# Out-degrees of a four-layer graph network: counted from edge one-hots on TensorE, or summed from the count blocks in the first SAGE layer

## The chip, the cores and the metric

One core of a Trainium2 chip runs the whole program. The metric is the device time of one execution in microseconds (us), the median of several runs. The kernel before takes 6470.04 us (median of 3 runs, 6466.65 to 6471.73).

## The reference, cut to what matters

6250 nodes with 256 features, 106250 edges (`src`, `dst`; sorted by `dst`), 64 attributes on each edge. Four graph layers follow one another, each with a residual and a layer norm: an attention layer, three SAGE layers between two products, a two-way convolution, a last convolution. The change concerns the number of edges that leave each node, and the dot products of the edge attributes.

```python
edge_index = jnp.stack([src, dst])
x = _layernorm(x + _L0_gnn_ref(x, edge_attr_64, W, A, src, dst))   # logits add e_feat @ a_e for each edge
x = _layernorm(x + _L1_gnn_ref(x, ..., edge_index))
...
# inside _L1_gnn_ref: its dst is edge_index[0], so the degree counts src
deg = segment_sum(ones_like(dst), dst, n)
deg = maximum(deg, 1.0)[:, None]
for l in range(3):
    agg = segment_sum(h[src], dst, n) / deg
    h = relu(agg @ W_agg[l] + h @ W_self[l] + b_hid[l])
```

## The kernel before, in words

Nodes are padded to 49 tiles of 128 (`NT`). The stages run one after another, with a barrier of all engines between them; semaphores belong to a stage.

**Edge stage (`edges`, from L154).** It computes for each edge the dot product of its 64 attributes with a row of `A` (`logit_e`), counts the out-degrees (`deg_src`), and derives `mean_src = 1 / max(deg_src, 1)`. Edges come in 104 groups of 1024 (128 partitions x 8 edges), four groups to a "quad": 25 whole quads, one of three groups, and a last group of its own (`at_last`). SyncE loads a quad's attributes (1 MB) into one of four buffers `at`; from the fifth on, `load` waits until the multiplication of the quad four before is done. GpSimd multiplies (L320, `prod`, two buffers), VectorE sums each 64 (L253, `dots`). Between two such sums VectorE builds for each group two sets of one-hot rows from the source number: 8 x 128 columns for its low seven bits (L262, `hot`) and 8 x 49 for its tile (L267, `tile_hot`). TensorE multiplies the two, eight matmuls a group, into one PSUM tile `p_deg` (L343): entry (low, tile) is the degree. VectorE also copies the source and target numbers into the records `rec` (L279). SyncE's queue is in order: a_row, quad 0, the ids (six transfers), the other quads, the three-group one (L232, after a wait for `multiplied` to reach 22), the last group (L235, L238), the records (L242), and `src_row` and `key_row` (L245), then a wait until these are stored.

**Count blocks.** Later stages build in HBM a matrix of edge counts: `d1[p]` holds for the pair `p` of node tiles (2 x 128 columns) the counts of edges between each of the 6272 nodes (49 tiles of 128 rows) and these columns, in bf16. Its column sums are the out-degrees.

**SAGE layers (`layer`, L1515, three times; helper `Wide`, L2111).** For each of 25 pairs `p` of tiles (the last has one tile), the sum over neighbours is 49 x 2 matmuls of a 128x128 count block with the 512 columns of `two` (`h` in two fp32r halves). The blocks of a pair come in six chunks of seven tiles (`slot`, a ring of three) and one chunk of "spares" (seven tiles, or more where counts are large; a loop whose trips are read from `flags`, here one). ScalarE widens bf16 chunks to fp32r (`la_wide`, L2198, two pieces a chunk, four pieces of buffer; spares L2216), TensorE multiplies them (L2264, spares L2247 after the first chunk, in pair 0 after the fifth). `Wide.free` makes SyncE wait, before it loads a chunk into a slot, until the chunk there is widened.

The work behind a pair is done during the next pair: ScalarE copies `own` (L1669) and the sums scaled by `mean_src` into `agg` (L1670, `evict`), VectorE adds the second half (L1594, `add_half`), TensorE turns `agg` and `own` (L1733, L1735) ahead of its matmuls of tiles 11 and 13 and multiplies by the weights (L1754) ahead of tiles 16 and 19, VectorE adds the bias and takes the maximum with zero (L1602, L1604, `finish_value`). Every one of these orders is written out by hand. At the start of a layer VectorE makes `two` from `h` in seven steps of two instructions (L2223, L2225, `halve`); pair 0's matmuls wait for these steps, and its spares for all seven.

`deg_src` is read again by `degree_factors` between the first and the second SAGE layer.

Of the kernel before, what the change touches and what calls it, by code (L numbers as in the profile page):

```python
# [13 lines left out]
P = 128  # L14
# [51 lines left out]
def static(t):  # L66
    return isinstance(t, int)
# [21 lines left out]
class Kernel:  # L89
# [64 lines left out]
    def edges(self):  # L154
# [11 lines left out]
        with ExitStack() as c:  # L166
# [7 lines left out]
            src_lo = sb("src_lo", [P, NG, J], BF16)  # L174
            src_hi = sb("src_hi", [P, NG, J], BF16)
            ramp_i = sb("ramp_i", [P, P], I32)
            ramp = sb("ramp", [P, P], BF16)
# [4 lines left out]
            hot = sb("hot", [P, 2, J, P], BF16)  # L182
            part = hot[:, :, :, :].rearrange("p q j c -> p (q j c)").bitcast(I32)[:, 0:NG * J].rearrange("p (g j) -> p g j", j=J)
            tile_hot = sb("tile_hot", [P, 2, J, NT], BF16)
            most = sb("most", [P, NT], FP32)
            p_deg = c.enter_context(nc.psum_tensor("p_deg", [P, 512], FP32))
# [4 lines left out]
            numbered, cut, codes = sem("numbered"), sem("cut"), sem("codes")  # L191
            hot_ready, tile_ready, counted, kept = sem("hot_ready"), sem("tile_ready"), sem("counted"), sem("kept")
# [56 lines left out]
            def _(dve):  # L249
                def dots(i, b, groups, to):  # L250
                    dve.wait_ge(multiplied, i + 1)
                    dve.sem_inc(turns, 1)
                    dve.tensor_reduce(to.rearrange("p g j -> p (g j)"), prod[:, b, 0:groups * J, :], AX.X, ALU.add  # L253
                                      ).then_inc(summed, 1)

                def hots(i):
                    for k in range(QG):
                        g = i * QG + k
                        if not static(g) or g >= 2:
                            dve.wait_ge(counted, g - 1)  # L260
                            dve.sem_inc(turns, 1)
                        dve.tensor_tensor(hot[:, k % 2, :, :],  # L262
                                          src_lo[:, bass.ds(g, 1), :].rearrange("p g (j a) -> p (g j) a", a=1)
                                          .to_broadcast([P, J, P]),
                                          ramp[:, :].rearrange("p (a c) -> p a c", a=1).to_broadcast([P, J, P]),
                                          ALU.is_equal).then_inc(hot_ready, 1)
                        dve.tensor_tensor(tile_hot[:, k % 2, :, :],  # L267
                                          src_hi[:, bass.ds(g, 1), :].rearrange("p g (j a) -> p (g j) a", a=1)
                                          .to_broadcast([P, J, NT]),
                                          ramp[:, 0:NT].rearrange("p (a c) -> p a c", a=1).to_broadcast([P, J, NT]),  # L270
                                          ALU.is_equal).then_inc(tile_ready, 1)

                dve.memset(ids[:, :, NG - 1, :], PAD_NODE).then_inc(padded, 1)
                dots(0, 0, QG, logit_e[:, 0:QG, :])
                dve.wait_ge(numbered, 1)
                dve.tensor_copy(ramp[:, :], ramp_i[:, :]).then_inc(codes, 1)
                dve.wait_ge(loaded, 16 * n_loads)
                for w in range(2):
                    dve.tensor_copy(rec[:, :, :, w], ids[:, w, :, :]).then_inc(packed, 1)  # L279
                dve.tensor_scalar(part[:, :, :], ids[:, 0, :, :], P.bit_length() - 1, None, ALU.logical_shift_right  # L280
                                  ).then_inc(cut, 1)
                dve.wait_ge(cut, 1)
                dve.tensor_copy(src_hi[:, :, :], part[:, :, :]).then_inc(codes, 1)
                dve.wait_ge(codes, 2)
                dve.tensor_scalar(part[:, :, :], ids[:, 0, :, :], P - 1, None, ALU.bitwise_and).then_inc(cut, 1)
                dve.wait_ge(cut, 2)
                dve.tensor_copy(src_lo[:, :, :], part[:, :, :]).then_inc(codes, 1)
                dve.wait_ge(codes, 3)

                def body(i, q, r):  # L290
                    if not static(i) or i >= 1:
                        dots(i, q % 2, QG, logit_e[:, bass.ds(i * QG, QG), :])
                        hots(i - 1)

                over_quads(dve, body)
                hots(whole_quads - 1)
                dots(whole_quads, whole_quads % 2, left, logit_e[:, whole_quads * QG:NG - 1, :])
                dots(whole_quads + 1, (whole_quads + 1) % 2, 1, logit_e[:, NG - 1:NG, :])
                hots(whole_quads)
                dve.wait_ge(counted, NG)  # L300
                dve.tensor_copy(self.deg_src[:, :], p_deg[:, 0:NT]).then_inc(kept, 1)
                dve.wait_ge(kept, 1)
                dve.tensor_scalar(most[:, :], self.deg_src[:, :], 1.0, None, ALU.max).then_inc(kept, 1)
                dve.wait_ge(kept, 2)
# [2300 lines left out]
```

## Time and profile before

| | us |
|---|---|
| median of 3 runs | 6470.04 |
| the profiled execution, its own time | 6471.97 |
| its span in the profile | 6470.4 |
| busy: TensorE matmul | 5405.1 (84%) |
| busy: TensorE weight loads | 4053.1 (63%) |
| busy: VectorE | 2818.2 (44%) |
| busy: ScalarE | 2853.4 (44%) |
| busy: GpSimd | 1272.0 (20%) |

Times in the rows are in us from the start of the span, unless marked ns. Engines: PE is TensorE's matmul, PEld its weight load, DVE VectorE, ACT ScalarE, POOL GpSimd, SPq the queue on which SyncE issues transfers. "L262" is a line of the kernel, "out<-in" its tiles, and "[7.6 <-DVE x L253]" says that the engine sat idle for 7.6 us until that instruction released it. Busy time averages over stages that have different limits, so the views by stretch of time matter more here.

### The profile page before, as it was taken

The page shows a single profiled execution, that of the slowest core. Times are in us where ns is not written, and L with a number is a line of the kernel's source. Part 1 is how long each engine was busy: PE and PEld are TensorE (multiplying, and loading weights), DVE is VectorE, ACT ScalarE, POOL GpSimd, SP SyncE. Part 2 cuts the span into 40 slices and gives each one's busy share as a digit, 9 for nine tenths or more (in the row PEclk, how much of TensorE's full clock was granted, in tenths as well). Part 3 has the DMA queues.
Part 4 walks back from the last instruction along what each step waited for, and adds up shares of the span by engine and source line. Part 5 has one row for each costly group of instructions (what it writes and reads, how often), then busy time and mean ns, then how long its engine had stood idle before and what let it go on. Part 6 is the DMA issues. An engine that isn't in the chain of part 4 may idle for free. (4 is left out here: it accounts for less than half of the span.)

```text
span 6470.4 us, 104595 instructions
## 1 busy us (share of the span) xinstructions
PE 5405.1 (84%) x28907; PEld 4053.1 (63%) x28908; DVE 2818.2 (44%) x7749; ACT 2853.4 (44%) x4051; POOL 1272.0 (20%) x1171
## 2 busy tenths in 40 slices
PE   1155777777568888869998999899997999998999
PEld 0134655656445555558886888788886566666887
DVE  7965666666659999930002000222222222223111
ACT  0024555555426777735554555445554000003655
POOL 5607777777300000000000000000000000000010
PEclk9998999998789999989999999999998999998999
DMA  5314444444214555543333333333333566664554
GB/s 145 80 46 131 140 135 136 140 137 138 75 45 170 199 196 190 192 121 119 119 119 105 120 120 121 115 112 119 117 118 94 182 198 199 205 197 135 169 169 141
DMA packets 723545, 891.16 MB, mean 138 GB/s; under 512 B 239127, under 2 KB 568323, under 8 KB 717170
## 3 DMA queue, kind: packets, MB, share of 16 engines
q1 hardware_dynamic: 669394, 740.52, 36.8%
q0 software_dynamic: 54048, 149.34, 7.9%
q8 instruction: 56, 0.92, 0.1%
q14 instruction: 47, 0.39, 0.0%
HBM read 697.58 MB, written 192.05 MB: 137 GB/s over the span
## 5 line engine op out<-in xcount | busy, mean ns | idle before, releaser
L2264 PE MATMUL la_sums<-two,la_wide 128*128 128x512 f32 x6174 | 1566.4, 402 | 41.0 <-ACT la_wide L2198 41.0
L2264 PEld LDWEIGHTS la_sums<-two,la_wide 128*128 128x128 f32 x6174 | 1145.7, 189 | 267.7 <-issue 42.1
L2198 ACT ACTIVATE la_wide<-la_slot 128x896 fp32r<-128x896 bf16 x882 | 782.1, 943 | 503.9 <-PE la_sums L2264 414.8
L501 POOL DMA_INDIRECT at_rows<-tab_z,at_rec x832 | 898.6, 1080 | 455.2 <-issue 381.0
L1331 PE MATMUL fi_sums<-fi_comp,fi_hot 128*128 128x400 bf16 x3136 | 599.4, 334 | 98.0 <-DVE fi_comp L1279 95.5
L1279 DVE TENSOR_SCALAR fi_comp<-fi_ramp,fi_vt 128x800 bf16<-128x800 f16 x1568 | 661.7, 422 | 0.0
L694 PE MATMUL at_sums<-at_rows,at_w_e 128*128 128x257 f32 x2432 | 613.5, 409 | 41.2 <-ACT at_w_e L655 41.2
L694 PEld LDWEIGHTS at_sums<-at_rows,at_w_e 128*128 128x128 f32 x2432 | 482.9, 204 | 149.1 <-issue 79.1
L2280 PE MATMUL gg_sums<-two_g,gg_wide 128*128 128x512 f32 x2058 | 481.1, 392 | 19.8 <-ACT gg_wide L2198 15.3
L1331 PEld LDWEIGHTS fi_sums<-fi_comp,fi_hot 128*128 128x128 bf16 x3136 | 281.4, 98 | 344.5 <-DVE fi_comp L1279 174.8
L1303 ACT ACTIVATE fi_s<-fi_sums 128x800 bf16<-128x800 f32 x392 | 333.2, 850 | 328.3 <-PE fi_sums L1331 328.3
L2280 PEld LDWEIGHTS gg_sums<-two_g,gg_wide 128*128 128x128 f32 x2058 | 389.7, 190 | 103.3 <-issue 15.8
L1278 DVE TENSOR_SCALAR fi_hot<-fi_ramp,fi_vt 128x128 bf16<-128x128 f16 x1568 | 389.5, 248 | 11.2 <-PE fi_sums L1331 1.4
L2198 ACT ACTIVATE gg_wide<-gg_slot 128x896 fp32r<-128x896 bf16 x294 | 279.5, 952 | 236.1 <-PE gg_sums L2280 219.3
L2396 PE MATMUL fb_sums<-parts,fb_slot 128*128 128x384 bf16 x2058 | 357.2, 330 | 29.3 <-DVE parts L1910 29.3
L687 PE MATMUL at_w_turned<-ident,at_w 128*128 128x128 f32 x1216 | 191.1, 308 | 218.5 <-ACT at_w L651 215.6
L2421 PE MATMUL fb_sums<-parts,fb_slot 128*128 128x384 bf16 x2058 | 354.4, 326 | 0.0
L1677 ACT ACTIVATE la_xT<-la_pT 128x512 f32<-128x512 f32 (+1 forms) x245 | 125.1, 511 | 482.2 <-PE la_pT L1735 310.4
L1573 POOL DMA_DIRECT2D la_xt<-x_d x49 | 26.7, 546 | 1570.5 <-POOLq L1021 1414.1
L641 ACT ACTIVATE at_shifted<-at_logit,a_dst 128x1024 f32<-128x1024 f32 x152 | 174.5, 1148 | 355.9 <-DVE at_tmax L576 338.8
L1602 DVE TENSOR_TENSOR room<-la_pY,bias 128x256 f32 (+1 forms) x98 | 41.6, 424 | 651.9 <-PE la_pY L1754 651.9
L1594 DVE SCALAR_TENSOR_TENSOR la_agg<-la_sums,mean_src,la_agg 128x256 f32<-128x256 f32 x147 | 71.2, 484 | 580.1 <-ACT la_agg L1670 580.1
(299 smaller groups left out, 7185.6 us busy)
## 6 DMA issues: line engine op xcount, KB each, us to landing
la_slot<-d SPq DMA_DIRECT2D x432, 256.0 KB
la_slot<-d SPq DMA_DIRECT2D x432, 192.0 KB
d<-fi_s SPq DMA_DIRECT2D x49, 1568.0 KB, 6.0
d<-fi_t SPq DMA_DIRECT2D x49, 1536.0 KB, 6.0
fb_slot<-d SPq DMA_DIRECT2D x294, 224.0 KB
gg_slot<-d SPq DMA_DIRECT2D x294, 224.0 KB
at_keys<-key_row SPq DMA_DIRECT2D x104, 512.0 KB, 4.0
fb_slot<-d SPq DMA_DIRECT2D x144, 256.0 KB
```

Of the source, the lines that this page charges most:

```text
L501: pool.indirect_dma_start(out=rows[:, s, j, :], out_offset=None, in_=table, in_offset=bass.IndirectOffsetOnAxis(ap=rec[:, s, j, 0:1], axis=0),
L687: last = nc.tensor.transpose(w_turned[:, j, :], w[:, j, :], self.ident[:, :])
L694: last = nc.tensor.matmul(sums[:, bass.ds(sl * 512, F + 1)], w_e[:, j, :], rows[:, s, j, 0:F + 1], start=(j == 0), stop=(j == J - 1))
L1278: dve.tensor_scalar(hot[:, j % 2, i, :], ramp[:, 0:P], vt[:, q, 1, i, j:j + 1], None, ALU.is_equal)
L1279: last = dve.tensor_scalar(comp[:, j % 2, i, :], ramp[:, :], vt[:, q, 0, i, j:j + 1], None, ALU.is_equal)
L1303: act.activation(s16[:, q, :, j * RB:(j + 1) * RB].rearrange("p (u s) c -> p u s c", u=2), sums[:, j % 2, :, 0:SW // 2].rearrange("p u (s ...
L1331: last = nc.tensor.matmul(sums[:, j % 2, u, 0:SW // 2], hot[:, j % 2, i, :], comp[:, j % 2, i, u * SW // 2:(u + 1) * SW // 2], start=(i == ...
L2198: act.activation(self.wide[:, k % HALVES, :, :], a, ACT.Copy).then_inc(self.widened, 1)
L2264: last = self.nc.tensor.matmul(sums[o], self.wide[:, (s * m + o) % HALVES, v, :], two[:, t, :, :].rearrange("p k f -> p (k f)"), start=(t ...
L2280: last = self.nc.tensor.matmul(out, self.wide[:, k % HALVES, v, :], two[:, t, :, :].rearrange("p k f -> p (k f)"), start=(t == 0), stop=(t ...
L2396: last = self.nc.tensor.matmul(sums[o][:, 0:hi - lo], self.slot[:, s, t % 7, o * P:(o + 1) * P], now[:, t, lo:hi], start=(t == 0 and i == ...
L2421: last = self.nc.tensor.matmul(sums[o][:, 0:hi - lo], self.halves(s)[:, u, :], now[:, t, lo:hi], start=(t == 0 and i == 0), stop=(t == NT ...
```

## The change

Degrees are no longer counted in the edge stage. There the one-hots, the matmuls into `p_deg` and the degree arithmetic go, the multiplication of attributes moves from GpSimd to VectorE (`prod` made and summed by one engine), and the copies into `rec` move to ScalarE. In SAGE layer 0 VectorE sums each chunk of count blocks over its seven tiles (`tally`: a reduction with the tile as innermost axis, 512 bytes apart, 256 results), joins it to a running total, and a matmul with a column pair of ones sums over partitions at the end of the pair. VectorE then takes the degree and its reciprocal (`take_degree`), and ScalarE's scaled eviction waits for it. A slot can be loaded again only when its chunk is widened and tallied. The halving steps of layer 0 are interleaved with the tallies of pair 0; in the other layers nothing changes.

```diff
@@ edges
-                def dots(i, b, groups, to):
...
+                def dots(i, b, groups, values, to):
+                    n = groups * J
+                    if not static(i) or i >= 2:
+                        dve.wait_ge(summed, i - 1)
+                        dve.sem_inc(turns, 1)
+                    dve.tensor_tensor(prod[:, b, 0:n, :], values, a_row[:, :, :].to_broadcast([P, n, E_DIM]), ALU.mult
+                                      ).then_inc(multiplied, 1)
                     dve.wait_ge(multiplied, i + 1)
                     dve.sem_inc(turns, 1)
-                    dve.tensor_reduce(to.rearrange("p g j -> p (g j)"), prod[:, b, 0:groups * J, :], AX.X, ALU.add
-                                      ).then_inc(summed, 1)
+                    dve.tensor_reduce(to.rearrange("p g j -> p (g j)"), prod[:, b, 0:n, :], AX.X, ALU.add).then_inc(summed, 1)
...
+            @block.scalar
+            def _(act):
+                act.wait_ge(loaded, 16 * n_loads)
                 for w in range(2):
+                    act.activation(rec[:, :, :, w], ids[:, w, :, :], ACT.Copy).then_inc(packed, 1)
...
-                pool.iota(ramp_i[:, :], pattern=[[1, P]], base=0, channel_multiplier=0).then_inc(numbered, 1)
-                pool.wait_ge(a_in, 16)
...
-            @block.tensor
-            def _(pe):
@@ layer, VectorE
+                def tally(p, q, s):
+                    m = len(members(p))
+                    dve.wait_ge(wide.came[s % SLOT3], p * 64 + (s // SLOT3) * 32 + 32)
+                    dve.sem_inc(tally_turns, 1)
+                    a = wide.slot[:, s % SLOT3, :, 0:m * P].rearrange("p t c -> p c t")
+                    if s == 0:
+                        if not static(p) or p >= 2:
+                            dve.wait_ge(counted, p - 1)
+                            dve.sem_inc(tally_turns, 1)
+                        dve.tensor_reduce(total[:, q, 0:m * P], a, AX.X, ALU.add).then_inc(wide.tallied, 1)
+                        dve.wait_ge(wide.tallied, p * (SLOTS - 1) + 1)
+                        dve.sem_inc(tally_turns, 1)
+                    else:
+                        n = dve.snap(shares)
+                        dve.tensor_reduce(share[:, 0:m * P], a, AX.X, ALU.add).then_inc(wide.tallied, 1)
+                        dve.wait_ge(wide.tallied, p * (SLOTS - 1) + s + 1)
+                        join(q, m, n)
+                def join(q, m, n):
+                    dve.sem_inc(tally_turns, 1)
+                    dve.wait_ge(joined, n + 1)
+                    dve.sem_inc(tally_turns, 1)
+                    dve.tensor_tensor(total[:, q, 0:m * P], total[:, q, 0:m * P], share[:, 0:m * P], ALU.add).then_inc(joined, 1)
+                    dve.wait_ge(joined, n + 2)
+                    dve.sem_inc(tally_turns, 1)
+                    dve.reg_add(shares, shares, 1)
...
+                def take_degree(p):
+                    m = len(members(p))
+                    at = bass.ds(p * 2, m)
+                    dve.wait_ge(counted, p + 1)
+                    dve.sem_inc(tally_turns, 1)
+                    dve.tensor_copy(self.deg_src[:, at], pD[:, 0:m, 0]).then_inc(degree_kept, 1)
+                    dve.wait_ge(degree_kept, p * 2 + 1)
+                    dve.sem_inc(tally_turns, 1)
+                    dve.tensor_scalar(most[:, 0:m], self.deg_src[:, at], 1.0, None, ALU.max).then_inc(degree_kept, 1)
+                    dve.wait_ge(degree_kept, p * 2 + 2)
+                    dve.sem_inc(tally_turns, 1)
+                    dve.reciprocal(self.mean_src[:, at], most[:, 0:m]).then_inc(meant, 1)
+                def counting_body(p, q, u):
+                    late = wide.spares_after(p)
+                    if not static(p) or p >= 1:
+                        take_degree(p - 1)
+                        tally(p, q, 0)
+                        tally_spares(p, q)
+                        for o in range(2):
+                            add_half(p - 1, 1 - q, o)
+                        tally(p, q, 1)
+                        tally(p, q, 2)
+                        for o in range(2):
+                            finish_value(p - 1, o)
+                        for s in (3, 4, 5):
+                            tally(p, q, s)
+                    else:
+                        for s in range(SLOTS):
+                            wide.halve(dve, h, two, (s,))
+                            if 1 <= s <= 5:
+                                tally(p, q, s - 1)
+                        tally_spares(p, q)
+                        tally(p, q, 5)
+                    end_tally(p)
@@ layer, ScalarE, evict
                         act.activation(own[:, o, :], of(n), ACT.Copy).then_inc(own_kept, 1)
+                        if first:
+                            act.wait_ge(meant, p + 1)
+                            act.sem_inc(act_turns, 1)
@@ layer, TensorE, behind the matmuls of a pair
+                    if first:
+                        if not static(p) or p >= 1:
+                            pe.wait_ge(degree_kept, p * 2 - 1)
+                        pe.wait_ge(totals, p + 1)
+                        for o in members(p):
+                            last = nc.tensor.matmul(pD[:, o, :], total[:, q, o * P:(o + 1) * P], ones[:, :], start=True, stop=True)
+                        last.then_inc(counted, 1)
@@ Wide.free
+        if self.tallied and (s >= SLOT3 or not static(p) or p >= 1):
+            sp.sem_inc(self.sp_turns, 1)
+            sp.wait_ge(self.tallied, p * (SLOTS - 1) + s - (SLOT3 - 1))
```

`tally_spares` reduces the spares into `share` in the same way, in the loop of `flags` trips, and joins them; `end_tally` raises `totals`, on which the two matmuls with the ones wait. All of `total`, `share` and `ones` are fp32.

## Rows read from the trace of the kernel before

**Rows 1.** The page's second part: busy tenths of forty slices (161.8 us each), VectorE

```profile
DVE  7965666666659999930002000222222222223111
```

**Rows 2.** Windows, edge stage and steady first layer: window, its us, busy of each engine, clock

```profile
24.90:355.80 330.90, 51.17 (x832) 40.17 (x832) 305.17 (x246) 0.00 (x0) 209.10 (x29) 1.00 0.39 90
2850.00:3480.00 630.00, 629.67 (x2871) 520.12 (x2869) 56.76 (x142) 340.33 (x443) 0.00 (x0) 1.00 0.39 116
```

**Rows 3.** Groups by line and shape, edge stage: busy us, mean ns of one | idle

```profile
L262 DVE TENSOR_TENSOR hot<-src_lo,ramp 128x1024 bf16<-128x1024 bf16 x104 | 151.2, 1454 | 0.0
...
L253 DVE TENSOR_REDUCE logit_e<-prod 128x2048 f32 x20 | 45.4, 2272 | 0.0
...
L253 DVE TENSOR_REDUCE logit_e<-prod 128x8 f32<-128x512 f32 x1 | 0.7, 665 | 0.0
```

**Rows 4.** Timeline of the edge stage, VectorE and GpSimd: start us, us, instruction

```profile
95.86 16.07 POOL L320 TENSOR_TENSOR prod<-at,a_row 128x2048 f32<-128x2048 f32 x2 [7.63 <-DVE logit_e L253]
...
100.44 1.21 DVE L262 TENSOR_TENSOR hot<-src_lo,ramp 128x1024 bf16<-128x1024 bf16 x1
...
104.25 3.33 DVE L262 TENSOR_TENSOR hot<-src_lo,ramp 128x1024 bf16<-128x1024 bf16 x1
```

**Rows 5.** Timeline, start of the edge stage

```profile
50.15 14.38 POOL L320 TENSOR_TENSOR prod<-at,a_row 128x2048 f32<-128x2048 f32 x3 [14.51 <-DMA at<-in_edge_attr_dram]
```

**Rows 6.** Timeline of SP's queue, end of the edge stage

```profile
277.86 0.38 SPq L232 DMA_DIRECT2D at<-in_edge_attr_dram  x1
...
297.78 9.26 SPq L245 DMA_DIRECT2D key_row<-ids  x1
```

**Rows 7.** What SyncE waited for, 275 to 356 us: us in total, times, longest

```profile
SPq L166 <- DMA key_row<-ids: 12.5, 1, 12.5
```

**Rows 8.** Timeline, last VectorE instruction of the edge stage

```profile
354.35 0.47 DVE L305 RECIPROCAL mean_src<-most 128x49 f32<-128x49 f32 x1
```

**Rows 9.** Timeline, start of the first layer

```profile
2836.86 2.02 DVE L2225 TENSOR_TENSOR two<-room,two 128x1792 fp32r<-128x1792 f32 x1
...
2839.33 5.46 PE L2247 MATMUL la_sums<-two,la_wide_spare 128*128 x14 [4.90 <-DVE two L2225]
...
2844.62 6.51 PE L2264 MATMUL la_sums<-two,la_wide 128*128 128x512 f32 x28
```

**Rows 10.** Timeline, one pair in the middle of the first layer

```profile
3008.52 0.42 ACT L1669 ACTIVATE la_own<-room 128x256 f32 x1
...
3009.44 0.49 DVE L1594 SCALAR_TENSOR_TENSOR la_agg<-la_sums,mean_src,la_agg 128x256 f32<-128x256 f32 x1 [10.46 <-ACT la_agg L1670]
...
3011.54 3.34 PE L2247 MATMUL la_sums<-two,la_wide_spare 128*128 x14
...
3016.53 0.38 PE L1733 MATMUL la_pT<-ident,la_agg 128*128 128x128 f32 x2
...
3016.89 1.18 PE L2264 MATMUL la_sums<-two,la_wide 128*128 128x512 f32 x4
...
3021.91 0.42 DVE L1602 TENSOR_TENSOR room<-la_pY,bias 128x256 f32 x1 [11.31 <-PE la_pY L1754]
...
3025.01 0.42 DVE L1602 TENSOR_TENSOR room<-la_pY,bias 128x256 f32 x1 [2.36 <-PE la_pY L1754]
...
3035.32 0.42 ACT L1669 ACTIVATE la_own<-room 128x256 f32 x1
```

**Rows 11.** Groups of VectorE over the whole run, small and strided instructions

```profile
L1613 DVE TENSOR_TENSOR la_xt<-la_xt,bias_out 128x256 f32<-128x256 f32 x49 | 20.6, 420 | 0.0
...
L2453 DVE BATCH_NORM_AGGREGATE la_mean_var<-la_stats 128x2 f32<-128x6 f32 x49 | 8.9, 182 | 7.2 <-DVE la_stats L2450 1.5
...
L935 DVE TENSOR_TENSOR s_apart<-halves 128x49 f32<-128x49 f32 x1 | 0.2, 245 | 0.0
...
L2529 DVE TENSOR_SCALAR room<-room 128x49 f32<-128x49 f32 x1 | 0.2, 213 | 1.2 <-PEq L420 1.2
L936 DVE TENSOR_TENSOR s_apart<-s_apart 128x49 f32<-128x49 f32 x1 | 0.2, 211 | 0.0
```

More of the change, by code:

```diff
@@ L282, in _ @@
[L282 to L293, printed above, removed]
@@ L304, in _, with body @@
-                dve.wait_ge(kept, 2)
-                dve.reciprocal(self.mean_src[:, :], most[:, :]).then_inc(kept, 1)
-                dve.wait_ge(kept, 3)
-                dve.wait_ge(summed, whole_quads + 2)
+                    dve.tensor_reduce(to.rearrange("p g j -> p (g j)"), prod[:, b, 0:n, :], AX.X, ALU.add).then_inc(summed, 1)
+                def body(i, q, r):
+                    dve.wait_ge(attr_in[q], r * 16 + 16)
+                    dve.sem_inc(turns, 1)
+                    dots(i, q % 2, QG, at[:, q, :, :].rearrange("p g (j d) -> p (g j) d", j=J), logit_e[:, bass.ds(i * QG, QG), :])
@@ L311, in _ @@
                 pool.memset(at_last[:, :, :], 0.0).then_inc(cleared, 1)
[L312 to L349 removed]
+                pool.wait_ge(cleared, 1)
     def ranges(self):
@@ L1524, in sem @@
                 return self.sem(c, f"la{l}_{nm}")
-            wide = Wide(self, c, f"la{l}", 2 * P)
+            first = l == 0
+            wide = Wide(self, c, f"la{l}", 2 * P, first)
             agg = sb("agg", [P, 2, F], FP32)
@@ L1535, in layer @@
             act_turns, raised, made = sem("act_turns"), sem("raised"), sem("made")
+            if first:
+                total = sb("total", [P, 2, 2 * P], FP32)
+                share = sb("share", [P, 2 * P], FP32)
+                ones = sb("ones", [P, 2], FP32)
+                most = sb("most", [P, 2], FP32)
+                pD = c.enter_context(nc.psum_tensor(f"la{l}_pD", [P, 2, 2], FP32))
+                shared, joined, totals, filled = sem("shared"), sem("joined"), sem("totals"), sem("filled")
+                counted, degree_kept, meant = sem("counted"), sem("degree_kept"), sem("meant")
+                tally_turns = sem("tally_turns")
             if final:
@@ L1641, in body @@
                                 finish_out(p - 1, 1 - q, u - 1 + q, o)
-                wide.halve(dve, h, two)
-                self.over_pairs(dve, body)
+                if first:
+                    dve.memset(ones[:, :], 1.0).then_inc(filled, 1)
+                    dve.wait_ge(filled, 1)
+                    self_trips = wide.trips(dve)
+                    shares = dve.alloc_register("la_dve_shares")
+                    spares = dve.alloc_register("la_dve_spares")
+                    dve.reg_mov(shares, 0)
+                    dve.reg_mov(spares, 0)
+                    dve.sem_inc(joined, 1)
@@ L1645, in _ @@
+                if first:
+                    self.over_pairs(dve, counting_body)
+                    take_degree(NP - 1)
+                else:
+                    wide.halve(dve, h, two, range(SLOTS))
+                    self.over_pairs(dve, body)
                 add_half(NP - 1, 0, 0)
@@ L2064, in body @@
                         tail(p - 1, 1 - q, u - 1 + q)
-                wide.halve(dve, g, two)
+                wide.halve(dve, g, two, range(SLOTS))
                 self.over_pairs(dve, body)
@@ L2111, with __init__ @@
 class Wide:
-    def __init__(self, k, c, name, width):
+    def __init__(self, k, c, name, width, tally=False):
         nc = k.nc
@@ L2217, in widen_spares, with halve @@
             act.reg_add(self.act_spares, self.act_spares, 1)
-    def halve(self, dve, h, two):
-        for s in range(SLOTS):
+    def halve(self, dve, h, two, those):
+        for s in those:
             own = slice(s * 7, s * 7 + 7)
```

106 lines of the change are left out of this document (34 added, 72 removed).

## The prediction

> **What bounds the kernel now.** I began with the slices: VectorE is busy for 7 and 9 tenths of the first two slices, where the edge stage lies, and for less than one tenth of the 19th to 21st, where the first SAGE layer lies [rows 1]. So the change takes work from where VectorE is full to where it is nearly idle. The windows say it exactly: in the edge stage, 24.90 to 355.80, VectorE is busy for 305.2 of 330.9 us and TensorE for 51; in the steady part of the first SAGE layer TensorE is busy for 629.7 of 630 us, VectorE for 57 [rows 2]. The edge stage is bound by VectorE, the layer by TensorE.
>
> The groups of the edge stage show what fills VectorE: the one-hot rows take 1454 ns each in the mean, 151 us in all [rows 3]. The timeline adds why: the same instruction takes 1.21 us, and 3.33 us while GpSimd multiplies. GpSimd, too, needs 16.07 us there for two multiplications [rows 4]. They slow each other.
>
> For the layer I read one pair. From one eviction to the next it takes 26.8 us (3008.52 to 3035.32); the pair's matmuls start 14 matmuls of 0.23 us ahead of the spares at 3011.54, thus at 3008.3 [rows 10]. Counted from there, TensorE wants `agg` at +8.2, hands the two products to VectorE at +13.6 and +16.7, and ends at +26.8.
>
> **Edge stage.** It removes 208 one-hot instructions, 832 matmuls and the degree arithmetic, and leaves on VectorE a product and a sum for each quad. The sum is 2.27 us. The slope between the 2048 and the 512 element sums is (2272 - 665) / 1536 = 1.046 ns an element [rows 3]. A VectorE product of two tensors takes 0.42 us for 256 elements [rows 11], so 0.42 + 1792 x 1.046 ns = 2.29 us for 2048. Between an instruction and one that waits for it across a semaphore increment lie 7.2 us / 49 = 0.15 us [rows 11]. One quad: 2.29 + 0.15 + 2.27 = 4.7 us.
>
> The second quad can't start before its attributes are there, at 50.15 as now [rows 5]; GpSimd's move doesn't alter that. VectorE would then be through at 50.15 + 24 x 4.7 + 3.7 (three groups) + 1.5 (last) = 168. But SyncE's queue ends later. SyncE passes its wait for the 22nd product at 277.86, issues `key_row` until 307.04 and waits 12.5 us more for it: 41.7 us in all [rows 6, 7]. This tail is hidden now, since VectorE works until 354.82 [rows 8]. After the change the 22nd product is done at 50.15 + 20 x 4.7 + 2.3 = 146.6, and the stage ends at 188.3. **Gain: 354.8 - 188.3 = 166.5 us.** The copies into the records, now ScalarE's, are hidden behind the attributes' loads; uncovered they would cost a few us once. GpSimd loses its multiplications and has nothing behind them. The attribute loads want 1 MB in 4.7 us; no row here prices them at that rate, and if each took 5.4 us the gain would be 16 us smaller.
>
> **One tally.** It reduces 7 x 256 bf16 elements, 512 bytes apart, to 256 sums; no row shows that instruction. At the slope above: 0.665 + 1280 x 1.046 ns = 2.0 us. Below, no row shows VectorE reducing faster than this, but a bf16 mode can't be excluded: 1.0 us. Above, the rows of 49 elements show strides: a tensor-tensor operation takes 211 ns on adjacent elements and 245 ns with both inputs strided, 0.69 ns more an element, which makes 1792 elements 1.24 us dearer, 3.24 us. A one-input instruction, strided in and out, takes 213 ns [rows 11]. The reduction has one input, so I stay with 2.0. Joining adds 0.42 for the sum and four passes of a wait and an increment, 0.15 each, and register instructions, which I put at 0.2: one joined tally 3.2 us, tally 0 2.3 us, spares with their loop 3.4 us.
>
> **A steady pair.** TensorE gets two fp32 matmuls of two columns. The four turns, with waits ahead of them, move it by 0.36 us (3016.53 to 3016.89) [rows 10]; two fp32 products with exposed weight loads should be like that or somewhat dearer: 0.5 us, between 0.25 and 1.0. The deadlines move with it: 8.7, 14.1, 17.2 and 27.3. VectorE's chain is: degree sums seen at +0.65 (0.5 and a handover), `take_degree` (three instructions of at most 0.18 with increments) until 1.7, tally 0 until 4.0, spares 7.4, the two `add_half` until 8.6 (the first at 8.0, wanted at 8.7: near), tallies 1 and 2 until 15.0, the first `finish_value` 15.8, the second not before 17.2, so 18.0, then three tallies: 27.6. TensorE's matmul with the ones waits for the last. Chain and TensorE are level: a pair takes about **27.7 us, 0.9 more, for 23 pairs 21 us**. ScalarE's eviction starts some 1.4 us later, behind it are the widenings of chunks 1 and 2, of which the first is wanted only after the spares. SyncE's queue: the first chunk of the next pair can now be loaded only after tally 3, at about +20; the layer moves 116 GB/s [rows 2], which makes 448 KB 3.9 us, and TensorE wants it at +27. Covered, though with less than before.
>
> **First and last pair.** In pair 0 five tallies go between the halving steps: 2.3 + 4 x 3.2 = 15.1 us, and 0.3 for the setup. TensorE already waits there for the last step, 4.90 us, until 2839.33 [rows 9], so nothing hides it: **+15.4 us**. The last pair has one tile, 49 matmuls, some 15 us of TensorE; VectorE's tallies halve only in part (2.1 us each). Its chain comes to about 20.4: +5, and +2 for the degree ahead of the last eviction: **+7 us**.
>
> Sum: -166.5 + 21 + 15.4 + 7 = -123. The profiled execution took 6471.97 us, 1.9 above the median of 6470.04; 6471.97 - 123 = 6349, and at the median's level 6347.
>
> **Rivals.**
> *The strided read costs.* With x us more for a tally's reduction, VectorE is behind from x = 0.4 on and a pair takes 25.7 + 7x. At x = 1.24 that is 34.4 us: +7.6 x 23 = 175; with pair 0 at 15.4 + 5 x 1.24 = 21.6 and the last pair at 7 + 4 = 11 the layer gives 207 us back, against 166.5: 6470 + 41 = 6511, slower. The turning point is x = 1.0, a reduction of 3.0 us. For it: the two-input strided row; against it: the one-input row, 213 ns [rows 11]. The Trainium skill (Advanced Engine Details and Errata, SBUF Cachelines) says that reads which come to a different 16-byte line each time pay a penalty; every element of a tally does. By that rule this rival would be the forecast. The one-input row speaks against it. I give it 0.11 with its full price, and 0.18 for a smaller one or dearer register instructions (x of 0.4 to 0.8: a pair 28.5 to 31.3 us, total 6368 to 6436).
>
> *The gain is not all seen.* Attribute loads or the SyncE tail take 16 us longer: 6363. Chance 0.08. At no change (within 13 us of 6470) the first rival would have to come out near x = 1.0 by accident: 0.03.
>
> *The layer hides it all.* If a reduction takes less than 1.9 us or increments less than I think, a pair is at 27.1 to 27.3, pair 0 at +12: 6325 to 6338. Chance 0.12.
>
> **Numbers.** Forecast 0.48, with 6332 to 6364 as its own range; the others as given. Likeliest 6347. The range takes in the cheap layer and most of the smaller strided price: 6318 to 6440. Over 0.2% (13 us, about what a measurement of this kernel can tell from no change) faster: 0.48 + 0.18 + 0.08 + 0.12 = 0.86; within: 0.03; slower: 0.11.
>
> **What would show it.** An edge stage that ends near 188 on SyncE's wait for `key_row`, with VectorE through 20 us earlier; products of 2.3 us on VectorE; reductions of 2.0 us in the layer (3.2 for the first rival); pairs of 27.7 us with TensorE waiting for the totals by some tenths; spares of pair 0 some 15 us later. I would be wrong if pairs took over 29 us, or if the edge stage still ran beyond 200.

## The result, and the profile after

The changed kernel takes 6575.25 us, the median of 4 runs (6566.29 to 6586.73), against 6470.89 us for the kernel before (4 runs, 6466.65 to 6476.44): a ratio of 1.0163, with an interval of 1.0150 to 1.0176. It is slower by 104 us, outside the forecast range. The profiled execution is the slowest of the four: it took 6586.73 us with a span of 6585.2 us, 114.8 us more than the span of before (6470.4); the two traces are compared on this footing.

The order of the views is that of the prediction. First VectorE's slices, from the page's second part; each is 164.6 us here:

```profile
DVE  6466666666699997777777100032222322123111
```

In place of the gap of the 19th to 21st slice [rows 1] the layer's slices, the 17th to 22nd, are all busy for seven tenths. Next the windows (the window, its us, busy time of TensorE, its weight loads, VectorE, ScalarE and GpSimd, then the granted clock, the DMA share and GB/s): the edge stage, and the layer from the end of pair 0 to the last pair.

```profile
24.90:189.80 164.90, 0.00 (x0) 0.00 (x0) 117.07 (x55) 3.05 (x3) 0.53 (x1) 1.00 0.80 181
2701.00:3570.00 869.00, 718.08 (x2922) 573.72 (x2921) 662.45 (x512) 344.59 (x442) 0.00 (x0) 0.91 0.28 85
```

These answer to [rows 2]. The edge stage has shrunk from 330.9 to 164.9 us. But TensorE, busy for 629.7 of 630 us of the layer before at a granted clock of 1.00, is now busy for 718 of 869, at 0.91, and VectorE for 662, not the 57 in 630 of before. So the edge stage gave what it should, and the layer took more than that back. The marks of both sides of the layer, from the timeline, show how much (start, us, engine, line, tiles):

```profile
2635.36 1.43 SPq L961 DMA_DIRECT2D w_own<-in_L_gnn_W_self_dram  x1
...
2692.68 5.61 PE L2298 MATMUL la_sums<-two,la_wide_spare 128*128 x14 [11.70 <-DVE two L2276]
...
3567.72 1.79 PE L2298 MATMUL la_sums<-two,la_wide_spare 128*128 x7
...
3602.77 0.37 SPq L961 DMA_DIRECT2D w_own<-in_L_gnn_W_self_dram  x1
```

And the marks of before that [rows 9] doesn't have, its pair 0 having its spares at 2839.33:

```profile
2804.14 0.43 SPq L1034 DMA_DIRECT2D w_own<-in_L_gnn_W_self_dram  x1
...
3465.33 1.75 PE L2247 MATMUL la_sums<-two,la_wide_spare 128*128 x7
...
3491.05 0.37 SPq L1034 DMA_DIRECT2D w_own<-in_L_gnn_W_self_dram  x1
```

| from, to | before | after | more |
|---|---|---|---|
| first weights to spares of pair 0 | 35.2 | 57.3 | +22.1 |
| spares of pair 0 to those of pair 24 | 626.0 | 875.0 | +249.0 |
| spares of pair 24 to the next weights | 25.7 | 35.1 | +9.3 |
| the layer | 686.9 | 967.4 | +280.5 |

280.5 less the 166.1 of the edge stage, which is shown next, is 114.4, of the 114.8 between the two executions. Of the rest, the stages between the two took 2.7 us less and those behind the layer 3.1 us more.

The end of the edge stage, from the timeline:

```profile
145.12 2.28 DVE L244 TENSOR_TENSOR prod<-at,a_row 128x2048 f32<-128x2048 f32 x1
147.43 0.38 SPq L221 DMA_DIRECT2D at<-in_edge_attr_dram  x1
147.65 2.29 DVE L248 TENSOR_REDUCE logit_e<-prod 128x2048 f32 x1 [0.25 <-DVE prod L244]
...
167.14 9.28 SPq L234 DMA_DIRECT2D key_row<-ids  x1
...
168.34 0.69 DVE L248 TENSOR_REDUCE logit_e<-prod 128x8 f32<-128x512 f32 x1
189.77 0.37 SPq L302 DMA_DIRECT2D rg_rec<-rec_by_dst  x1
```

VectorE now does a product in 2.28 and a sum in 2.29 us, a quad every 4.73 us. The 22nd product ends at 147.40, SyncE passes its wait and issues until 176.42. VectorE is through at 169.03; the next stage's first issue comes at 189.77. In the trace of before that issue stands at 355.84: a gain of 166.1 us.

The groups of VectorE in the layer, by line and shape (count, busy us, mean ns of one, idle ahead of them):

```profile
L1604 DVE TENSOR_REDUCE la_share<-la_slot 128x256 f32<-128x1792 bf16 x120 | 398.8, 3323 | 28.5 <-DVE la_total L1612 28.5
...
L1599 DVE TENSOR_REDUCE la_total<-la_slot 128x256 f32<-128x1792 bf16 x24 | 80.3, 3346 | 3.7 <-issue 3.5
...
L1612 DVE TENSOR_TENSOR la_total<-la_total,la_share 128x256 f32<-128x256 f32 x144 | 61.3, 425 | 49.2 <-DVE la_share L1604 41.3 <-DVE la_share L1624 7.9
```

A tally's reduction takes 3.32 to 3.35 us, that of the spares 3.39, not 2.0. There are seven in a pair. One pair, to be held beside [rows 10]:

```profile
3000.79 0.75 PE L1813 MATMUL la_pD<-la_ones,la_total 128*128 128x2 f32 x4 [3.75 <-DVEq L1615]
...
3003.21 0.41 ACT L1699 ACTIVATE la_own<-room 128x256 f32 x1
...
3011.10 0.88 DVE L1531 SCALAR_TENSOR_TENSOR la_agg<-la_sums,mean_src,la_agg 128x256 f32<-128x256 f32 x2 [0.32 <-DVE la_total L1612]
...
3011.64 0.44 PE L1766 MATMUL la_pT<-ident,la_agg 128*128 128x128 f32 x2 [0.33 <-DVE la_agg L1531]
...
3015.03 1.02 PE L1787 MATMUL la_pY<-w_agg,la_xT 128*128 128x256 f32 x4
...
3015.89 1.03 PE L1787 MATMUL la_pY<-w_own,la_xT 128*128 128x256 f32 x4
3016.41 3.26 DVE L1604 TENSOR_REDUCE la_share<-la_slot 128x256 f32<-128x1792 bf16 x1 [0.40 <-DVE la_total L1612]
...
3020.76 0.42 DVE L1539 TENSOR_TENSOR room<-la_pY,bias 128x256 f32 x1 [0.33 <-DVE la_total L1612]
...
3021.33 1.81 PE L1787 MATMUL la_pY<-w_agg,la_xT 128*128 128x256 f32 x4 [3.03 <-DVE room L1539]
...
3022.94 1.91 PE L1787 MATMUL la_pY<-w_own,la_xT 128*128 128x256 f32 x4
...
3025.00 0.42 DVE L1539 TENSOR_TENSOR room<-la_pY,bias 128x256 f32 x1 [3.48 <-PE la_pY L1787]
...
3039.15 1.01 PE L1813 MATMUL la_pD<-la_ones,la_total 128*128 128x2 f32 x4 [3.71 <-DVEq L1615]
...
3041.85 0.41 ACT L1699 ACTIVATE la_own<-room 128x256 f32 x1
```

From one eviction of `own` to the next (L1699) it is 38.6 us here; the steady pairs, counted from TensorE's matmul with the ones (L1813) at 2701.42 to that at 3564.01, take (3564.01 - 2701.42) / 23 = 37.5 us in the mean. TensorE stops twice in a pair. It turns `agg` at 3011.64, 10.2 us after the pair's first matmul (3001.40), where the pair of before had it at 8.2. It comes late itself, since its first 14 matmuls take 4.92 us here and some 3.2 in the pair of before, and it waits only 0.33 us for VectorE: the first part of VectorE's work stops TensorE hardly at all, though for a TensorE at full clock it would have been late (an estimate from these figures: by some 2 us). The first product (two halves) is done at 3016.92, but VectorE has begun tally 2 at 3016.41 and takes the product only at 3020.76; TensorE's second product, which wants the same PSUM tile, waits 3.03 us for it. VectorE's next step in its order is then the second product, done at 3024.85, and it waits 3.48 us for that. At the pair's end TensorE waits 3.71 us more for the last tally. The list of waits from 2701 to 3570 gives the sums of these (us in total, times, longest):

```profile
PE la_pD L1813 <- DVEq L1615: 85.4, 23, 4.1
...
PE la_pY L1787 <- DVE room L1539: 61.3, 23, 3.1
DVE room L1539 <- PE la_pY L1787: 59.3, 23, 3.6
```

The second and the third row are each other's mirror, some 60 us each: one engine waits, then the other for it.

### The profile page after: what moved, and what is told of

Its sections match the earlier page's. It is cut to its first block and busy times, and to the rows that moved or that the text cites. A ratio compares the mean times of both kernels' runs of the same rounds, so it can differ in the third digit from the quotient of the medians.

```text
span 6585.2 us, 104807 instructions
## 1 busy us (share of the span) xinstructions
PE 5463.0 (83%) x28173; PEld 4081.0 (62%) x28174; DVE 3274.3 (50%) x7959; ACT 2861.2 (43%) x4053; POOL 1056.8 (16%) x1143
## 5 line engine op out<-in xcount | busy, mean ns | idle before, releaser
L2315 PE MATMUL la_sums<-two,la_wide 128*128 128x512 f32 x6174 | 1632.3, 414 | 47.4 <-ACT la_wide L2249 40.0
L2315 PEld LDWEIGHTS la_sums<-two,la_wide 128*128 128x128 f32 x6174 | 1187.5, 196 | 290.2 <-issue 31.9
L1604 DVE TENSOR_REDUCE la_share<-la_slot 128x256 f32<-128x1792 bf16 (+1 forms) x125 | 407.3, 3259 | 29.7 <-DVE la_total L1612 29.7
L1222 ACT ACTIVATE fi_t<-fi_turn 128x896 bf16<-128x896 bf16 x343 | 309.0, 941 | 0.0
```

The lines of the kernel that those rows point to most:

```text
L1604: dve.tensor_reduce(share[:, 0:m * P], a, AX.X, ALU.add).then_inc(wide.tallied, 1)
L2315: last = self.nc.tensor.matmul(sums[o], self.wide[:, (s * m + o) % HALVES, v, :], two[:, t, :, :].rearrange("p k f -> p (k f)"), start=(t ...
```

## The experiments

The theory was that the step between the elements read makes the reduction dear, and that this price, seven times a pair, is the whole loss. Rivals were that the price is not the step's but that of a short innermost axis of seven or of widening bf16 (then adjacent reads would be as dear); that it comes from company in the layer, where ScalarE and the transfers touch the same slots; and that joins, increments and waits cost it.

**`e_steps`: the reduction alone.** VectorE runs each instruction three times with a wait between. Beside the start of the first round the output is stored (DMA busy for 0.74 of 38 to 60 us), beside the second and third nothing runs, and every instruction takes the same time in all three. It computes nothing of the reference.

```diff
+                go(dve.tensor_reduce(res[:, :], slot16[:, :, :].rearrange("p t c -> p (t c)").rearrange("p (c t) -> p c t", t=7), AX.X, ALU.add))
...
+                go(dve.tensor_reduce(res[:, :], wide16[:, 0:7168].rearrange("p (c t k) -> p c t k", t=7, k=4)[:, :, :, 0], AX.X, ALU.add))
...
+                go(dve.tensor_reduce(res[:, :], slot16[:, :, :].rearrange("p t c -> p c t"), AX.X, ALU.add))
```

These are L112, L114 and L117: adjacent, 8 bytes apart, and the tally's own form, 512 bytes apart.

> Computes nothing of the reference: a series of VectorE instructions, each alone, three times over. 256 sums of seven bf16 values with the values 2, 4, 8, 16, 32 and 512 bytes apart; the same in fp32, 4 and 1024 bytes apart; 128 sums of four in PSUM, 4 and 512 bytes apart; a copy and an addition of 1792 adjacent elements; strided tensor-scalar and tensor-tensor operations; the 49-element operation on the softmax column, at 1028 and at 1024 bytes. Theory 1, the step in SBUF is what costs: the bf16 reduction takes 2.0 us at small steps and 3.2 to 3.4 at 512 bytes, fp32 likewise, and PSUM shows no difference. By the Trainium skill (Advanced Engine Details and Errata, SBUF Cachelines) it should turn dearer where the step passes half a 16-byte line, between 8 and 16 bytes. Theory 2, bf16 input is what costs: 3.3 us at every step in bf16, 2.0 in fp32. Theory 3, the transfers into the ring and ScalarE's reads beside it cost: 2.0 us here at every step. The addition of 1792 adjacent elements should take 2.0 us and the copy 1.0 to 2.0.

The groups by line and shape (count, busy us, mean ns of one):

```profile
L115 DVE TENSOR_REDUCE res<-wide 128x256 f32<-128x1792 bf16 x3 | 9.9, 3291 | 0.1
L125 DVE TENSOR_TENSOR sum<-sum,slot 128x1792 f32<-128x1792 f32 x3 | 9.6, 3216 | 0.1
L119 DVE TENSOR_REDUCE res<-slot 128x256 f32<-128x1792 f32 x3 | 9.5, 3166 | 0.1
L117 DVE TENSOR_REDUCE res<-slot 128x256 f32<-128x1792 bf16 x3 | 9.5, 3153 | 0.1
L123 DVE TENSOR_TENSOR sum<-sum,slot 128x1792 f32<-128x1792 f32 x3 | 6.1, 2026 | 0.1
L118 DVE TENSOR_REDUCE res<-slot 128x256 f32<-128x1792 f32 x3 | 6.1, 2020 | 0.1
L112 DVE TENSOR_REDUCE res<-slot 128x256 f32<-128x1792 bf16 x3 | 6.1, 2020 | 0.1
L114 DVE TENSOR_REDUCE res<-wide 128x256 f32<-128x1792 bf16 x3 | 6.1, 2020 | 0.1
...
L124 DVE TENSOR_SCALAR sum<-slot 128x1792 f32<-128x1792 f32 x3 | 6.0, 2002 | 0.1
...
L120 DVE TENSOR_REDUCE res<-ps 128x128 f32<-128x512 f32 x3 | 2.1, 691 | 0.1
L121 DVE TENSOR_REDUCE res<-ps 128x128 f32<-128x512 f32 x3 | 2.1, 691 | 0.1
```

The same 1792 elements cost 2020 ns adjacent (L112) and at a step of 8 bytes (L114), and 3291 ns at 16 bytes (L115); beyond that it hardly changes, 3351 at 32 bytes (L116) and 3153 at 512 (L117). fp32 tells the same: 2020 adjacent, 3166 at 1024 bytes (L118, L119). So the axis of seven and the bf16 cost nothing, and the step costs (3153 - 2020) / 1792 = 0.63 ns an element. That is near the 0.69 ns which I had read from the two-input row of [rows 11] and then set aside. A tensor-tensor operation with one of its inputs in this form pays it, too (L123 2026, L125 3216 ns). A tensor-scalar operation with the same strided read takes 2002 ns (L124), no more than an adjacent tensor-tensor one. In the kernel the reduction takes 3323 ns, 170 above the 3153 alone: company can have cost a twentieth, no more. (That it is company is not shown; alone, too, the strided forms differ by up to 200 ns.)

**`e_adjacent`: the tally with adjacent reads.** Each reduction reads the same bytes of its slot (in all pairs but the last), but seven neighbours at a time. The sums, and so degrees and means, are of other elements than the reference's.

```diff
-  a = wide.slot[:, s % SLOT3, :, 0:m * P].rearrange("p t c -> p c t")
+  a = wide.slot[:, s % SLOT3, :, :].rearrange("p t c -> p (t c)")[:, 0:7 * m * P].rearrange("p (c t) -> p c t", t=7)
```

> The changed kernel with one thing other: each tally sums seven adjacent elements of the chunk instead of the seven tiles, so the same instruction on the same data at a step of 2 bytes; the degrees come out as other numbers. Theory 1 (the step): reductions of 2.0 us, pairs of 27.5 to 28.5 us instead of 37, total 6340 to 6375 us. Theories 2 and 3 (bf16, or the traffic beside it): reductions of 3.3 us and the total of the changed kernel, 6575.

Measured: 6335.53 us (6326.36 to 6339.54), a ratio to the kernel before of 0.9795 (0.9779 to 0.9812): the change would be a gain of 131 us. The group of its reductions:

```profile
L1604 DVE TENSOR_REDUCE la_share<-la_slot 128x256 f32<-128x1792 bf16 x120 | 242.1, 2017 | 28.5 <-DVE la_total L1612 28.5
```

Nothing is altered but the step, and 240 us go away. The steady pairs take 27.4 us, from 2722.66 to 3325.97 for 22 of them, and the marks of the layer come 15.1, 14.5 and 6.3 us above those of before, 35.9 in all. That it is a few us below its expectation is those 35.9, where the forecast's terms had 43.

**`e_short`: the tally reads one tile of seven.** All instructions, joins, increments and waits stay; the reductions are 418 ns. It leaves out six sevenths of the count.

```diff
-  a = wide.slot[:, s % SLOT3, :, 0:m * P].rearrange("p t c -> p c t")
+  a = wide.slot[:, s % SLOT3, 0:1, 0:m * P].rearrange("p t c -> p c t")
```

> The changed kernel with each tally reading only the first of the seven tiles (256 elements), so every wait, increment, join and degree matmul stays and only the reading goes; the degrees come out as other numbers. If reading is all that holds TensorE, a pair takes 26.8 plus about 0.5 for the degree matmuls, 27.3, pair 0 costs some 7 us, total 6320 to 6335. If the handshakes or the degree ahead of the eviction themselves stall TensorE, pairs stay above 28 us and the total above 6350.

Measured: 6316.38 us (6315.37 to 6323.71), ratio 0.9774 (0.9758 to 0.9790). A pair takes 27.30 us (L1699 at 3006.67 and 3033.97), with TensorE's matmul with the ones at 0.50 us and no wait ahead of it. So the machinery without its reductions costs TensorE 0.5 us a pair, and nothing on VectorE reaches the path: the rival of the joins falls. The total is 4 us below its expected range. In the profiled execution the layer takes 708.5 us, 21.6 more than before, which makes 6326; what lies below that is outside the layer (see `e_chunk_adds`).

**`e_edge_only`: the edge stage's half.** No tallies; degrees are a constant, so degrees and means are not the reference's.

```diff
-            first = l == 0
+            first = False
...
+                dve.memset(self.deg_src[:, :], 17.0)
+                dve.memset(self.mean_src[:, :], 1.0 / 17.0)
```

> Only the edge stage of the change: no tallies in the first SAGE layer, and the degrees are set to a constant. The edge stage ends at 189 as in the changed kernel, the layer takes what it took before: total 6470 - 166 = 6304, between 6300 and 6308. If part of the loss lies elsewhere than in the first SAGE layer (another state of TensorE's clock after the shorter edge stage, other stages later), the total is above 6315.

Measured: 6300.93 us (6288.17 to 6310.61), ratio 0.9743 (0.9726 to 0.9760). The next stage begins at 190.03 and the layer takes 688.9 us, 2 more than before.

**`e_layer_only`: the layer's half.** The edge stage of before, degrees and all, with the tallies in the layer.

```diff
-                def dots(i, b, groups, values, to):
+                def dots(i, b, groups, to):
...
+                def hots(i):
...
```

> The other half of the change alone: the edge stage of before (which counts the degrees, too) and the tallies in the first SAGE layer. If the halves add up, 6466 + (6575 - 6301) = 6740, between 6725 and 6755. If the shorter edge stage had left something behind that slowed the layer (clock, buffers at other addresses), this kernel is clearly faster than 6720.

Measured: 6745.47 us (6738.26 to 6754.31), ratio 1.0424 (1.0408 to 1.0440). The next stage begins at 357.35, the layer takes 967.3 us. The halves add up: from 6466, -165 and +279 make 6580, the changed kernel 6575. What GpSimd or VectorE do in the edge stage has no part in the layer's loss.

**`e_reorder`: the first product is finished ahead of tally 2.** This asks what the mutual wait at the products is worth by itself.

```diff
-                        tally(p, q, 1)
-                        tally(p, q, 2)
-                        for o in range(2):
-                            finish_value(p - 1, o)
+                        tally(p, q, 1)
+                        finish_value(p - 1, 0)
+                        tally(p, q, 2)
+                        finish_value(p - 1, 1)
```

> The changed kernel with the first finish_value moved ahead of tally 2, nothing else. In the changed kernel TensorE waits 2.7 us a pair for the first finish_value ahead of its second product, and then VectorE waits 2.6 us for that product. If this mutual wait is why a pair takes some 2 us more than VectorE's chain, the second product now runs beside tally 2, a pair takes 34.5 to 36 us instead of 37 to 38, total 6515 to 6545. If the clock TensorE has after its waits is the cause, or VectorE has no other slack, it stays at 6565 to 6580.

Measured: 6530.82 us (6527.78 to 6533.99), ratio 1.0098 (1.0082 to 1.0113), 44 us below the changed kernel. Its waits between 2701 and 3520:

```profile
PE la_pD L1813 <- DVEq L1615: 130.4, 23, 6.0
...
DVE room L1539 <- PE la_pY L1787: 27.8, 23, 1.6
```

TensorE's wait for `room` is gone from the list, VectorE's wait for the product is down from 59.3 to 27.8 us, and TensorE waits longer at the end of the pair (130.4 instead of 85.4 us), since VectorE's chain is what sets the pair now. A pair takes 35.8 us ((3508.78 - 2721.87) / 22). The mutual wait was worth 1.7 us a pair, and the layer is 40.6 us shorter (926.9). Order alone can't mend it: without the waits for products, 1.2 us a pair, VectorE's work still takes 34.6 us, where a TensorE that waits for nothing takes 27.3.

**`e_chunk_adds`: no strided read but one.** VectorE adds the chunks as they lie, all seven tiles of columns at once, into an fp32 tile of the same shape (chunk 0 is a copy), and reduces that once a pair. The two products are finished behind tallies 3 and 4. The tile shares its room with weights that later layers want, which are loaded with the second layer's.

```diff
-                        dve.tensor_reduce(share[:, 0:m * P], a, AX.X, ALU.add).then_inc(wide.tallied, 1)
...
-                        join(q, m, n)
+                        dve.tensor_tensor(chunk[:, :, 0:m * P], chunk[:, :, 0:m * P], a, ALU.add).then_inc(wide.tallied, 1)
...
+                def sum_chunk(p, q):
...
+                    dve.tensor_reduce(total[:, q, 0:m * P], chunk[:, :, 0:m * P].rearrange("p t c -> p c t"), AX.X, ALU.add
+                                      ).then_inc(joined, 1)
```

> Degrees counted in the layer without strided reads of each chunk: VectorE adds the seven tiles of a chunk as they lie (1792 adjacent elements, 2.03 us; the first a copy of 1.09) into one fp32 buffer, and reduces that once a pair with the strided step (3.2 us). The buffer takes the room of weights that only the last SAGE layer needs, which are loaded a layer later. VectorE's chain for a pair: 1.7, copy 3.0, spares 5.5, add_half 6.6, three additions 13.5, finish_value at 14.9, an addition, finish_value 18, an addition 20.3, reduction 23.7, under TensorE's 27.3. Pairs of 27.3 us, pair 0 some 11 us longer, total 6301 + 13 + 11 + 4 = 6329, between 6320 and 6340: faster than before by 2.1% and than the run with adjacent reads by little. If TensorE still waits for the totals or for agg, above 6345.

Measured: 6314.92 us (6309.03 to 6317.68), ratio 0.9764 (0.9750 to 0.9777), a little below its expectation. Two groups of VectorE:

```profile
L1598 DVE TENSOR_TENSOR late<-late,la_slot 128x1792 f32<-128x1792 f32 x120 | 242.5, 2021 | 13.7 <-DVE late L1598 13.3 <-DVE late L1608 0.4
...
L1619 DVE TENSOR_REDUCE la_total<-late 128x256 f32<-128x1792 f32 x24 | 81.9, 3412 | 5.9 <-DVE late L1598 5.7
```

The window of the steady layer, 599 us of it (columns as above):

```profile
2701.00:3300.00 599.00, 599.00 (x2768) 495.88 (x2767) 421.19 (x374) 322.15 (x414) 0.00 (x0) 1.00 0.38 117
```

A copy, six additions of 2.02 us and one strided reduction of 3.41 stand in place of seven reductions of 3.3 and six joins. TensorE is busy for all 599 us of the window, at a granted clock of 1.00, and a pair takes 27.3 us. VectorE's reduction ends 3.8 us ahead of the matmul that wants it (3021.82 and 3025.60), so the rest of its work is hidden.

Not all of the gain belongs to the edit. The layer takes 711.6 us, 24.7 more than before; with the 166.1 of the edge stage that makes 6329, as expected. The other 14 us lie in no stage that was altered: the attention stage, from its first load of records (322.87) to the next stage's first weights (1584.97), takes 1262 us here, and 1277 to 1281 in the traces of before, of the changed kernel and of `e_adjacent`; `e_reorder` has 1264 and `e_short` 1270. The code of that stage is the same in all, and no run shows why it varies. So a difference of some 15 us between two of these versions is not to be put down to the edit without the stages' marks.

**`e_chunk_and_stores`: and the edge stage's tail hidden.** As the last, and the stores of `rec_by_dst`, `src_row` and `key_row` go on ScalarE's queue, behind its copies.

```diff
-                for w, row in enumerate((self.src_row, self.key_row)):
-                    sp.dma_start(row.rearrange("(g p j) -> p g j", p=P, j=J), ids[:, w, :, :]).then_inc(stored, 16)
-                sp.wait_ge(stored, 48)
...
+                for w, row in enumerate((self.src_row, self.key_row)):
+                    act.dma_start(row.rearrange("(g p j) -> p g j", p=P, j=J), ids[:, w, :, :]).then_inc(stored, 16)
+                act.wait_ge(stored, 48)
```

> As the kernel with chunk additions, and the stores of the records and of src_row and key_row go from SyncE's queue, where they stand behind all attribute loads, to ScalarE's, which is free in the edge stage. If the tail of SyncE's queue sets the end of the edge stage, it now ends with VectorE at 170 instead of 189: 19 us less, total about 6310. If the 26624 small stores slow the attribute loads beside them, VectorE waits for attributes and part of the 19 us is lost; more than 10 us lost would show as gaps ahead of the products.

Measured: 6299.57 us (6281.94 to 6303.19), ratio 0.9732 (0.9719 to 0.9745), the fastest version: 2.7% under the kernel before, and by the medians 4.2% under the changed one. From its timeline:

```profile
74.84 18.18 ACTq L269 DMA_DIRECT2D key_row<-ids  x1
...
170.15 0.39 SPq L301 DMA_DIRECT2D rg_rec<-rec_by_dst  x1
```

`key_row` is issued by 93.0, beside VectorE's products, and the next stage begins at 170.15 instead of 189.77, one us after VectorE is through. The total is 10 us below the 6310 expected, and 15.4 below `e_chunk_adds`, whose attention stage was the short one; here that stage takes 1277 us. The marks show the edit's own 19.6 us. This shows that SyncE's queue was what ended the edge stage, as the prediction had it.

## Why the prediction was wrong, point by point

**The step that failed** is in "One tally": "The reduction has one input, so I stay with 2.0". It measures 3.32 to 3.39. Both prices stood in [rows 11], and I chose between them by the number of inputs. But the row that I believed, 213 ns for 49 elements, is a tensor-scalar operation, and I held it beside an adjacent tensor-tensor one. Such an operation is faster when adjacent (the layer's other one, L1541 in the changed kernel, takes 294 ns for 256 elements, where a tensor-tensor one takes 425), so a surcharge would not show in that comparison. The trace of before held the fair comparison, the same kind of instruction (a maximum with a number) on 49 adjacent elements:

```profile
L303 DVE TENSOR_SCALAR most<-deg_src 128x49 f32<-128x49 f32 x1 | 0.2, 190 | 0.0
```

Against this the 213 ns are 23 more, 0.47 ns an element, which makes 1792 elements 0.84 us dearer, near the rival's turning point of 1.0: the one-input row, too, spoke for a price. (By the rival's own formula that price makes some 6443, still a small gain; the loss needs the two-input row's.) `e_steps` agrees at full size. Strided, such an operation takes 2002 ns; its adjacent form was not run, but two adjacent rows of before, 294 ns for 256 elements (L1604) and 577 for 800 (L1455), put it at some 1.1 us (an estimate), so the step costs it about 0.5 ns an element. The reduction, adjacent, is as slow as the tensor-tensor operation (2020 and 2026 ns), and pays as it does. The two-input row was the right one: 0.69 ns an element read from it, 0.63 measured alone, 0.73 in the layer.

**The rule that spoke against the change was right, and it was at hand.** The Trainium skill (Advanced Engine Details and Errata, SBUF Cachelines) says that a 16-byte line wants at least two reads for full speed. `e_steps` agrees: no price at a step of 8 bytes (2020 ns), the whole price at 16 (3291 ns); steps between the two were not run. I gave the rival that follows from it 0.11. What would have settled it was in reach: the row of the other kind of instruction was no evidence against the rule, and beside L303 it was evidence for it.

**The rest of the sum, step by step:**

| step | predicted | changed kernel | with adjacent reads |
|---|---|---|---|
| one quad | 4.7 | 4.73 | |
| 22nd product done | 146.6 | 147.4 | |
| edge stage, gain | 166.5 | 166.1 | |
| a reduction | 2.0 | 3.3 to 3.4 | 2.02 |
| the matmuls with the ones | 0.5 | 0.75 to 1.0 behind a wait | 0.50 |
| a steady pair | 27.7 | 37.5 | 27.4 |
| pair 0 | +15.4 | +22.1 | +15.1 |
| last pair | +7 | +9.3 | +6.3 |
| all | 6347 | 6575 | 6336 |

With the one term put right, every other one is within a few us (the 23 steady pairs by 6), and the median is 11 us from the forecast; `e_chunk_adds` and `e_short` confirm the 27.3 us of a pair whose VectorE has room. Joins and register instructions were sized nearly right: a joined tally takes 4.5 us (3.3, 0.43 and waits of 0.33 and 0.40), where 3.2 and the 1.3 more of the reduction make 4.5.

**The rival and what it missed.** It had the mechanism, the sign and pair 0 (21.6, measured 22.1), but gave 6511. Its formula, 25.7 + 7x, gives 35.0 us for the measured x of 1.33; the pair takes 37.5. (The 25.7 is half a microsecond short by the prediction's own chain: 27.6 less the 1.4 us of waiting for the second product are 26.2. That would make 35.5.) The difference is the order of VectorE's work: the first product is finished only after tally 2, both engines stop there in turn, and `e_reorder` shows 1.7 us of it, at 35.8 us a pair. The formula took VectorE to be busy all the time, and it is not: it waits 59.3 us for products over 23 pairs, 2.6 each, of which some 1.6 are TensorE's lower clock behind its stop (an estimate from one pair, last section); without these waits a pair is 34.9 us. So 23 pairs of 2.5 us, 58, lie between the rival's formula and the trace.

**The other rivals.** The attribute loads kept up at the new rate: from the third quad on VectorE sat idle ahead of no product. The handover from a product to its sum took 0.25 us in the steady part, where 0.15 was forecast. SyncE's tail took 42.3 us, forecast 41.7. "The layer hides it all" is nearly what adjacent reads give.

## What to carry to other kernels

Before a reduction goes into a loop that has to stay hidden, price its read by the step of its innermost axis, and take the price from an instruction of the same kind: a strided row and an adjacent row may be compared only within one kind. Where an axis has to be summed that does not lie innermost, add the slabs as they lie and reduce once. And when an engine goes from idle to the bound, look again at the hand-offs inside its order: work placed where it was free to be late (the first product) makes two engines wait for each other.

## What the runs showed of the hardware that was not expected

- The price of a step is a cliff, not a slope: 1792 elements take 2020 ns at 2, 4 and 8 bytes and 3291, 3351 and 3153 ns at 16, 32 and 512 bytes. In fp32 1024 bytes cost the same (3166).
- From PSUM, 512 elements at a step of 512 bytes take VectorE 691 ns, as adjacent ones do (L120, L121 of `e_steps`).
- The granted clock fell after TensorE's short stops. The windows of one pair, the stop and the two products behind it:

```profile
3018.30:3021.30 3.00, 0.01 (x1) 0.00 (x0) 2.30 (x4) 0.00 (x0) 0.00 (x0) 1.00 0.12 23
3021.30:3024.30 3.00, 2.97 (x9) 2.37 (x9) 0.22 (x1) 0.00 (x0) 0.00 (x0) 0.55 0.36 130
```

  Idle for 3.0 us, it then worked at 0.55 of the full clock, near the lower of its two levels (1.2 and 2.4 GHz): the second product took 3.52 us (3021.33 to 3024.85), the first, at full clock, 1.89 (3015.03 to 3016.92). Over the layer the granted clock was 0.91, against 1.00 before [rows 2]. VectorE sets the pair, so the lower clock counts only where VectorE waits for TensorE: 1.6 us at the second product, and a quarter to half a microsecond at the matmuls with the ones, which took 0.75 and 1.01 us behind the stops of this pair (3000.79 and 3039.15), and 0.50 in `e_adjacent`, where TensorE waits 0.35 us in the mean ahead of them.
